# Block ends without Pool's descriptor drain, stage loads on two queues, and routing constants kept from the start, in a four-layer language-model tower

## The chip, the cores and the metric

The kernel runs on one core of one Trainium2 chip. The metric is the device time of one execution in microseconds; lower is better. The engines of the core are PE (TensorE, matmul), DVE (VectorE), ACT (ScalarE), POOL (GpSimd) and SP (SyncE, here only an issuer of DMAs). Each has its own instruction stream, and they meet at semaphores. Everything below is f32 unless a type is given.

## The reference

A token tower of four layers over 32 sequences of 128 tokens with 128 features: each layer computes `h = h + attn(layernorm(h))` and `h = h + ffn(layernorm(h))`.

```python
h = w_tok[ids]                                  # [32, 128, 128]
h = h + s4_mixer(layernorm(h))                  # L0: 4 depths x (2 S4 layers + a gated ffn)
h = h + moe_transformer(layernorm(h))           # L0: attention, then 64 experts, top 2
h = h + spike_attention(layernorm(h))           # L1
h = h + attention_and_experts(layernorm(h))     # L1: attention, then 8 experts, top 1
h = h + fractal_attention(layernorm(h))         # L2: one level of attention on this data
h = h + experts(layernorm(h))                   # L2: 8 experts, top 2
h = h + retention(layernorm(h))                 # L3: attention with a decay table and a gate
h = h + experts(layernorm(h)) + shared(layernorm(h))  # L3: 16 experts, top 4, and 2 shared ones
```

Every expert is a two-layer network 128 -> 512 -> 128. A token's rows go to its experts through a table of slots in HBM, and come back through another.

## The kernel before, in words

The kernel is a chain of about twenty **stages**. A stage is a `Stage` object with its own SBUF buffers and semaphores, and holds one `nc.Block()` in which each engine's program is written as a function (`@block.sync`, `@block.tensor`, ...). Four things come at its end. First the block's own end: every engine waits in a barrier, and Pool runs a DRAIN instruction ahead of it. Then `Stage.__exit__` (L95 to L98 of the listing) clears the stage's semaphores (L97: Pool runs a DRAIN and an `EVENT_SEMAPHORE_RANGE_CLEAR`), and a second barrier of all engines follows (L98: each engine has a DRAIN, Pool too). No instruction of the next stage starts ahead of that.

Stage names as they stand in the buffers' names: `s` set-up and tables, `s4k` kernels of the mixer (L251), `l0a` mixer (L742), `l0f_att`, `l1f_att`, `l2l`, `l3a` the four attention stages, all from one function (`Attention.run`, block L1439), `l0f_ex`, `l1f_ex`, `l2f_ex`, `l3f_ex` the expert stages (`stage_experts`, block L2435), `l1p` and `l1s` the spike attention, `l2o` the output of the fractal attention with the routing of layer 2 (L3299), `l3f_sh` the two shared experts (`stage_shared`, L2782), `..._co` stages that only combine.

**An attention stage** works on eight chunks of 512 rows. Its weights and rows of biases are loaded by SP first (L1443 to L1452), then the routing's constants (`Stream.load`, L2074 to L2079: gate weights, `r_iota`, `r_tri`, `r_token`, `r_bias`). Meanwhile PE transposes the first chunk. ACT copies it to `xt` after a wait for all of `w_in`, PE projects q, k and v, and SP then copies one operand, head by head in eight small DMAs, into a block-diagonal buffer `spread` (L1469); the semaphore `placed_by_head` counts them, and PE's first scores (L1531) wait for all eight. Pool has zeroed `spread` before (L1778, L1785). In the routing part DVE's `begin` (L2161) casts `r_tri` to bf16, sets `r_ones`, and makes the tags. Pool scatters every row to its experts' slots by indirect DMAs (L2367), 128 rows in one.

**An expert stage** has a ring of slots. For each block of 256 rows SP loads the rows `xin`, 514 KB of `weights` and the bias `rows` (L2447 to L2449) with one semaphore `loaded[k]` for the three. PE turns the rows (L2463) behind a wait for `loaded[k]`, and its order is turn(0), turn(1), first(0), turn(2), second(0), ... (L2471, L2481). DVE writes the output and Pool sends it back in two indirect DMAs a block (L2600).

**The shared experts** load `w1`, `w2`, `b1` and `b2` on SP under one semaphore, and every engine waits for the four.

Of the kernel before, what the change touches and what calls it, by code (L numbers as in the profile page):

```python
# [17 lines left out]
P = 128  # L18
# [35 lines left out]
class Core:  # L54


    def __init__(self, nc, ctx, ins):
# [5 lines left out]
        self.neg_half = sb("neg_half", [P, B])  # L63

# [56 lines left out]
def stage_setup(core, ids):  # L121

    nc, ins = core.nc, core.ins
    with Stage(core, "set") as st:
        ids_in, const_in, const_set = (st.sem(n) for n in ("ids_in", "const_in", "const_set"))
# [16 lines left out]
def stage_norm(core, name, src=None, dst=None, rows=None):  # L142
# [4 lines left out]
    with Stage(core, name) as st:  # L147
# [5 lines left out]
        with nc.Block() as block:  # L153
# [51 lines left out]
def s4_kernels(core, tables, kf, skip, ids, free, weights):  # L205
# [7 lines left out]
    with Stage(core, "s4k") as st:  # L213
# [17 lines left out]
        ker, ker_t = st.sb("ker", [P, 2, P]), st.sb("ker_t", [P, 2, P])  # L231
# [19 lines left out]
        with nc.Block() as block:  # L251
# [473 lines left out]
def stage_l0_attn(core, tables, kf, skip, weights, u):  # L725
# [4 lines left out]
    with Stage(core, "l0a") as st:  # L730
# [11 lines left out]
        with nc.Block() as block:  # L742
# [600 lines left out]
class Attention:  # L1343
# [32 lines left out]
    def run(self):  # L1376
# [5 lines left out]
        with Stage(core, self.name) as st:  # L1382
            sem = {n: st.sem(n) for n in (
                "w_in", "x_tr", "xt", "q_mm", "q", "k_mm", "k", "v_mm", "v", "cleared", "score", "score_read",
                "max", "exp", "p_tr", "pt", "pv", "rz", "o", "o_tr", "ot", "out_mm", "out", "bo",
                "g_mm", "gate", "ones", "weighted", "summed", "scaled")}
            placed_by_head = [st.sem("placed_even"), st.sem("placed_odd")]
# [25 lines left out]
            loads = len(w) + len(col_names) + len(row_names) + (not softmax)  # L1413
# [3 lines left out]
            if self.route:  # L1417
# [4 lines left out]
                loads += len(self.norm_rows)  # L1422
# [10 lines left out]

            def tile_at(b):
# [4 lines left out]
            with nc.Block() as block:  # L1439
                @block.sync  # L1440
                def _(sp):
                    for i, n in enumerate(self.norm_rows):
                        sp.dma_start(norm_rows[:, i, :], ins[n].partition_broadcast(P)).then_inc(sem["w_in"], 16)  # L1443
                    for n in self.w_names:
# [4 lines left out]
                    for n in row_names:  # L1449
                        sp.dma_start(row[n], ins[n].unsqueeze(0).partition_broadcast(P)).then_inc(sem["w_in"], 16)  # L1450
                    if not softmax:
                        sp.dma_start(decay[:, :, :], ins["decay"]).then_inc(sem["w_in"], 16)  # L1452
                    if route:
                        route.load(sp)
# [4 lines left out]
                    if route:  # L1459
                        sp.wait_ge(route.loaded, 16 * route.loads)  # L1460
# [2044 lines left out]
```

## Time and profile before

| what | value |
|---|---|
| time, median of 3 runs | 3379.4 us (3369.47 to 3380.34) |
| the profiled execution | 3378.78 us, of which the span from first to last instruction is 3376.6 us |
| mean granted clock of TensorE | 0.866 |
| busy share of PE, DVE, POOL, ACT | 74%, 55%, 45%, 36% |

The busy share is over the whole span. The kernel is a chain of stages, so what a change is worth is read inside each stage and at its ends. In the rows, L12 is line 12 of the kernel before; a name with q behind it (POOLq) is the engine's instruction queue, where drains, semaphore instructions and the issue of DMAs stand; "x8" is a count of instructions.

### The profile page before, as it was taken

To read this page: it belongs to the slowest core of one execution; us is meant where nothing else is said; L and a number is where in the kernel's file an instruction comes from. 1 tells how busy PE (TensorE), PEld (TensorE's weight loads), DVE (VectorE), ACT (ScalarE), POOL (GpSimd) and SP (SyncE) were. 2 spreads that over 40 slices of the span, in tenths; PEclk is the share of its full clock that TensorE was granted. 3 is DMA by queue.
4 is the path that set the end of the run, shared out by engine and by line. 5 is a ranking of instruction groups with operands and counts; after the bars stand their busy time and mean duration, and the time that the engine had idled before them with its cause. 6 is when DMAs were issued, how large, how long until landed. Compare 5 with 4: busy or idle time off the path is not lost. (4 is left out here: it accounts for less than half of the span.)

```text
span 3376.6 us, 48465 instructions
## 1 busy us (share of the span) xinstructions
PE 2491.3 (74%) x14025; PEld 1933.5 (57%) x14025; DVE 1846.2 (55%) x5474; ACT 1219.5 (36%) x2765; POOL 1520.3 (45%) x1434
## 2 busy tenths in 40 slices
PE   0089899999969949964669873995245598689993
PEld 0056665756647749961447672674234466469992
DVE  8868889787635631128835614677456466301114
ACT  0134334242456625533236541442011112335551
POOL 4356666675431345542111343343757146505552
PEclk9999999999989969986779886887566777899996
DMA  9699900000000137740000061000144211127775
GB/s 142 129 108 121 94 1 10 0 1 10 1 14 16 33 97 212 213 140 14 13 18 17 22 197 58 13 13 5 50 132 131 66 41 45 52 70 226 222 228 157
DMA packets 301222, 264.53 MB, mean 78 GB/s; under 512 B 49737, under 2 KB 263664, under 8 KB 300785
## 3 DMA queue, kind: packets, MB, share of 16 engines
q1 hardware_dynamic: 273456, 220.30, 30.5%
q0 software_dynamic: 23360, 39.95, 3.7%
q10 hardware_dynamic: 4224, 2.10, 0.2%
q8 instruction: 86, 1.41, 0.2%
q14 instruction: 96, 0.78, 0.1%
HBM read 170.55 MB, written 90.33 MB: 77 GB/s over the span
## 5 line engine op out<-in xcount | busy, mean ns | idle before, releaser
L1292 PE MATMUL l0a_ps_a<-s_zb,l0a_w 128*128 128x512 f32 x512 | 244.3, 603 | 13.6 <-DVE l0a_mid L1161 13.3
L986 POOL TENSOR_TENSOR l0a_spec<-l0a_prods 128x1024 f32<-128x1024 f32 x64 | 166.6, 2604 | 150.0 <-DVE l0a_prods L910 149.9
L2600 POOL DMA_INDIRECT returned<-l3f_ex_yout,l3f_ex_back x158 | 155.2, 982 | 65.7 <-issue 65.3
L1304 PEld LDWEIGHTS l0a_ps_o<-l0a_w,l0a_mid 128*128 128x128 f32 x1024 | 132.1, 191 | 66.0 <-issue 49.5
L2514 ACT ACTIVATE l3f_ex_mid<-l3f_ex_ps_u,l3f_ex_weights 128x256 f32<-128x256 f32 x316 | 124.0, 475 | 108.2 <-PE l3f_ex_ps_u L2471 108.1
L910 DVE TENSOR_TENSOR l0a_prods<-l0a_ps_a,s_kf 128x1024 f32<-128x1024 f32 x128 | 150.6, 1218 | 18.8 <-PE l0a_ps_a L820 9.5
L2531 DVE TENSOR_SCALAR l3f_ex_back<-l3f_ex_xin 128x2 int32<-128x2 f32 x79 | 13.4, 170 | 269.4 <-PE l3f_ex_ps_o L2481 269.4
L2367 POOL DMA_INDIRECT slots_in<-l_staged,l_to x128 | 126.8, 990 | 69.5 <-issue 68.9
L2481 PEld LDWEIGHTS l3f_ex_ps_o<-l3f_ex_weights,l3f_ex_mid 128*128 128x128 f32 x1264 | 153.4, 192 | 4.2
L2481 PE MATMUL l3f_ex_ps_o<-l3f_ex_weights,l3f_ex_mid 128*128 128x128 f32 x1264 | 153.8, 275 | 0.0
L2471 PE MATMUL l3f_ex_ps_u<-l3f_ex_xt,l3f_ex_weights 128*128 128x256 f32 x632 | 151.1, 382 | 0.0
L2600 POOL DMA_INDIRECT returned<-l0f_ex_yout,l0f_ex_back x128 | 125.8, 983 | 53.4 <-issue 52.9
L820 PE MATMUL l0a_ps_a<-l_u,s_dft 128*128 128x512 f32 (+1 forms) x256 | 128.1, 625 | 26.4 <-DVE l_u L898 26.4
L1224 ACT ACTIVATE s_zb<-l0a_ps_a,s_ff_b 128x512 f32<-128x512 f32 x128 | 87.4, 686 | 159.4 <-PE l0a_ps_a L1292 145.2
L833 PEld LDWEIGHTS l0a_ps_t<-s_dft,l0a_spec 128*128 128x128 f32 x1024 | 126.4, 194 | 29.1 <-issue 27.4
L2531 DVE TENSOR_SCALAR l0f_ex_back<-l0f_ex_xin 128x2 int32<-128x2 f32 x64 | 11.1, 174 | 236.6 <-PE l0f_ex_ps_o L2481 236.6
L1292 PEld LDWEIGHTS l0a_ps_a<-s_zb,l0a_w 128*128 128x128 f32 x512 | 89.6, 193 | 86.7 <-issue 67.7
L846 PE MATMUL l0a_ps_o<-s_out_w,l0a_gel 128*128 128x256 f32 (+1 forms) x512 | 126.7, 392 | 16.8 <-DVE l0a_z L920 16.8
L1304 PE MATMUL l0a_ps_o<-l0a_w,l0a_mid 128*128 128x128 f32 x1024 | 134.6, 276 | 6.1 <-DVE l0a_mid L1161 6.1
L1768 POOL TENSOR_TENSOR l2l_weighted<-l2l_pr,l2l_shifted 128x512 f32<-128x512 f32 x64 | 81.2, 1269 | 119.2 <-ACT l2l_pr L1699 92.7
L1161 DVE SCALAR_TENSOR_TENSOR l0a_mid<-l0a_ps_a,s_ff_b,s_zb 128x512 f32<-128x512 f32 x128 | 95.4, 746 | 69.0 <-ACT s_zb L1224 68.8
L2514 ACT ACTIVATE l0f_ex_mid<-l0f_ex_ps_u,l0f_ex_weights 128x256 f32<-128x256 f32 x256 | 100.5, 475 | 86.8 <-PE l0f_ex_ps_u L2471 52.8
(670 smaller groups left out, 6938.2 us busy)
## 6 DMA issues: line engine op xcount, KB each, us to landing
l3f_ex_weights<-in_L_ffn_packed_dram SPq DMA_DIRECT2D x79, 514.0 KB
l0f_ex_weights<-in_L_ffn_packed_dram SPq DMA_DIRECT2D x64, 514.0 KB
slots_in<-zero SPq DMA_DIRECT2D x1, 24897.0 KB, 217.4
l1f_ex_weights<-in_L_ffn_packed_dram SPq DMA_DIRECT2D x23, 514.0 KB
l3f_ex_xin<-slots_in SPq DMA_DIRECT2D x79, 129.0 KB
slots_in<-zero SPq DMA_DIRECT2D x1, 8256.0 KB, 84.7
l0f_ex_xin<-slots_in SPq DMA_DIRECT2D x64, 129.0 KB
returned<-zero SPq DMA_DIRECT2D x1, 8192.0 KB, 106.9
```

The costliest lines, as they stand in the source:

```text
L820: last = nc.tensor.matmul(self.ps_ri[:, k, m, :], self.dft[:, table, :], flat(chunk(self.u, i & (NCH - 1))), start=True, stop=True)
L833: last = nc.tensor.matmul(self.ps_y[:, k, P * g:P * g + P], self.spec[:, k, m, g, :], self.dft[:, table, :], start=(m == 0), stop=(m == 1))
L846: last = nc.tensor.matmul(self.ps_z[:, g // 2, 2 * P * (g % 2):2 * P * (g % 2) + 2 * P], self.gel[:, k, g, :], self.out_w[:, bass.ds(layer ...
L910: last = self.nc.vector.tensor_tensor(self.prods[:, k, 2 * n:2 * n + 2, :, :], self.ps_ri[:, k, :, :].rearrange("p m (g n) -> p m g n", n= ...
L986: nc.gpsimd.tensor_tensor(self.spec[:, k, :, :, :].rearrange("p m g n -> p m (g n)"), pairs[:, :, 0, :], pairs[:, :, 1, :], ALU.add).then_ ...
L1292: last = nc.tensor.matmul(self.ps_u[:, t, part, :], self.w1[:, col:col + P], self.xt[:, i % 2, :], start=True, stop=True)
L1304: last = nc.tensor.matmul(self.ps_o[:, i % 2, P * g:P * g + P], self.mid[:, i % 2, m, P * g:P * g + P], self.w2[:, m, :], start=(m == 0), ...
L2367: self.nc.gpsimd.indirect_dma_start(self.core.slots_in, bass.IndirectOffsetOnAxis(self.r.to[:, b, k:k + 1], 0), self.staged[:, j % self.ch ...
L2471: last = nc.tensor.matmul(ps_u[:, k % 2, m // 2, BS * (m % 2):BS * (m % 2) + BS], w1s[:, k, P * m:P * m + P], xt[:, k % 2, :], start=True, ...
L2481: last = nc.tensor.matmul(ps_o[:, k % 2, P * t:P * t + P], mid[:, k % 2, m, P * t:P * t + P], w2s[:, k, m, :], start=(m == 0), stop=(m == ...
L2514: last = nc.scalar.activation(mid[:, k % 2, m, :], ps_u[:, k % 2, m // 2, BS * (m % 2):BS * (m % 2) + BS], func, bias=b1s[:, k, m:m + 1])
L2600: nc.gpsimd.indirect_dma_start(core.returned[0:last_row + 1, :], bass.IndirectOffsetOnAxis(back[:, k, t:t + 1], 0), yout[:, k, t, :], None ...
```

## The change

Each block is opened with `no_gpsimd_drain=True`. `iota`, `token`, the bf16 triangle and the bf16 ones are made once in the set-up stage instead of in each of the four routing stages. In an attention stage SP loads only the q, k, v weights and the columns; the other loads go out on ACT's queue under a new semaphore `late_in`. The first chunk's eight placements are shared by SP and ACT, and PE's scores wait for the lower four heads (`placed_low`) and, in the second half, for the upper four (`placed_high`). In an expert stage `loaded[k]` becomes three semaphores, and PE turns rows once they are there. The shared experts' four loads are on two queues with a semaphore each. A small buffer of the mixer (`ker_t`) now lies inside another.

```diff
 # class Core: kept for the whole kernel
+        self.iota, self.token = sb("iota", [P, 1, P]), sb("token", [P, B])
+        self.before_bf, self.ones_bf = sb("before_bf", [P, P], BF16), sb("ones_bf", [P, P], BF16)
 # stage_setup
+                sp.dma_start(tri[:, :], ins["tri"]).then_inc(tri_in, 16)
                 sp.dma_start(core.ident[:, :], ins["ident"]).then_inc(const_in, 16)
-                sp.wait_ge(const_in, 16)
+                sp.dma_start(core.iota[:, :, :], ins["iota_row"].unsqueeze(1)).then_inc(const_in, 16)
+                sp.dma_start(core.token[:, :], ins["token"]).then_inc(const_in, 16)
+                sp.wait_ge(const_in, 48)
                 sp.wait_ge(ids_in, 16)
+            @block.vector
+            def _(dve):
+                nc.vector.memset(core.ones_bf[:, :], 1.0)
+                dve.wait_ge(tri_in, 16)
+                nc.vector.tensor_copy(core.before_bf[:, :], tri[:, :]).then_inc(cast, 1)
+                dve.wait_ge(cast, 1)
 # every block, 14 places
-        with nc.Block() as block:
+        with nc.Block(no_gpsimd_drain=True) as block:
 # Attention.run
+            loads = len(first_w) + len(col_names)
+            late_loads = len(late_w) + len(row_names) + (not softmax) + len(self.norm_rows)
+            def place_head(eng, c, h):
+                own = slice(HD * h, HD * h + HD)
+                done = (placed_low if h < UNIT else placed_high)[c % 2]
+                eng.dma_start(spread[own, c % 2, h, :], moving[own, c % 2, :]).then_inc(done, 16)
 ...
-                        for h in range(HEADS):
-                            own = slice(HD * h, HD * h + HD)
-                            sp.dma_start(spread[own, c % 2, h, :], moving[own, c % 2, :]).then_inc(placed_by_head[c % 2], 16)
+                        for h in range(HEADS if c else UNIT):
+                            place_head(sp, c, h)
 ...
-                        if g == 0 and half == 0:
-                            pe.wait_ge(placed_by_head[c % 2], 16 * HEADS * (c // 2 + 1))
+                        if g == 0:
+                            pe.wait_ge((placed_high if half else placed_low)[c % 2], 16 * UNIT * (c // 2 + 1))
 ...
 # Attention.run, ACT, behind q, k and v of chunk 0
+                    act.wait_ge(sem["k" if softmax else "q"], 1)
+                    act.wait_ge(sem["cleared"], 1)
+                    for h in range(UNIT, HEADS):
+                        place_head(act, 0, h)
 # Stream.begin, DVE
-        dve.wait_ge(self.loaded, 16 * self.loads)
-        nc.vector.tensor_copy(self.before_bf[:, :], self.tri[:, :])
-        nc.vector.memset(self.ones_bf[:, :], 1.0)
 # stage_experts
                 def turn(g, k):
-                    pe.wait_ge(loaded[k], 16 * per * (g // RING + 1))
+                    pe.wait_ge(x_in[k], 16 * (g // RING + 1))
 ...
                 def first(g, k):
+                    pe.wait_ge(w_in[k], 16 * (g // RING + 1))
                     pe.wait_ge(x_t, g + 1)
 # stage_shared, SP
-                sp.dma_start(w1s[:, :, :], w1.rearrange("s p f -> p s f")).then_inc(loaded, 16)
-                sp.dma_start(w2s[:, :, :, :], w2.rearrange("s (m p) d -> p s m d", p=P)).then_inc(loaded, 16)
-                sp.dma_start(b1s[:, :, :], b1.rearrange("s p m -> p s m")).then_inc(loaded, 16)
-                sp.dma_start(b2s[:, :, :], b2.partition_broadcast(P)).then_inc(loaded, 16)
-                sp.wait_ge(loaded, 64)
+                for k in range(S):
+                    sp.dma_start(w1s[:, k, :], w1[k]).then_inc(w1_in, 16)
+                sp.dma_start(b2s[:, :, :], b2.partition_broadcast(P)).then_inc(b2_in, 16)
+                sp.wait_ge(w1_in, 16 * S)
 # stage_shared, ACT
+                act.dma_start(b1s[:, :, :], b1.rearrange("s p m -> p s m")).then_inc(b1_in, 16)
+                act.dma_start(w2s[:, :, :, :], w2.rearrange("s (m p) d -> p s m d", p=P)).then_inc(w2_in, 16)
+                act.wait_ge(b1_in, 16)
```

What the option does to the built program: with it the block's end holds no DRAIN of Pool. The clear behind it (now L99) keeps Pool's DRAIN, and so does the second barrier (now L100), whose text is not touched.

The first place is the start of the attention stage of layer 0 on SP. Before, SP issues twelve loads (the first of the two `norm_rows` stands ahead of these rows) and then the placements of all chunks:

```order
37 L1443 DMA l0f_att_norm_rows<-in_L_ffn_ln_b_dram 128x128
38 L1445 DMA l0f_att_w<-in_L_ffn_wq_dram 128x128
39 L1445 DMA l0f_att_w<-in_L_ffn_wk_dram 128x128
40 L1445 DMA l0f_att_w<-in_L_ffn_wv_dram 128x128
41 L1445 DMA l0f_att_w<-in_L_ffn_wo_dram 128x128
42 L1448 DMA l0f_att_cols<-in_L_ffn_ln_g_dram 128x1
43 L1448 DMA l0f_att_cols<-in_L_ffn_ln_b_dram 128x1
44 L2074 DMA l0f_att_r_w<-in_L_ffn_wr_dram 128x64
45 L2075 DMA l0f_att_r_iota<-in_iota_row_dram 128x128
46 L2076 DMA l0f_att_r_tri<-in_tri_dram 128x128
47 L2077 DMA l0f_att_r_token<-in_token_dram 128x32
48 L1469 DMA l0f_att_spread<-l0f_att_kt 16x512 x64
```

Of the change, the same place on SP:

```order
39 L1465 DMA l0f_att_w<-in_L_ffn_wq_dram 128x128
40 L1465 DMA l0f_att_w<-in_L_ffn_wk_dram 128x128
41 L1465 DMA l0f_att_w<-in_L_ffn_wv_dram 128x128
42 L1468 DMA l0f_att_cols<-in_L_ffn_ln_g_dram 128x1
43 L1468 DMA l0f_att_cols<-in_L_ffn_ln_b_dram 128x1
44 L1454 DMA l0f_att_spread<-l0f_att_kt 16x512 x60
```

Five loads are left on SP, three routing constants are gone, and four of the 64 placements have moved. On ACT the same stage of the change now begins like this; before, ACT's first row in the stage was the copy to `xt`, and no DMA stood on ACT:

```order
280 L1674 DMA l0f_att_w<-in_L_ffn_wo_dram 128x128
281 L2111 DMA l0f_att_r_w<-in_L_ffn_wr_dram 128x64
282 L1682 DMA l0f_att_norm_rows<-in_L_ffn_ln_g_dram 128x128
283 L1682 DMA l0f_att_norm_rows<-in_L_ffn_ln_b_dram 128x128
284 L1693 ACTIVATE l0f_att_xt<-l0f_att_ps_m,l0f_att_cols 128x512
285 L1717 COPY l0f_att_qt<-l0f_att_ps_m 128x512
286 L1715 ACTIVATE l0f_att_kt<-l0f_att_ps_m 128x512
287 L1454 DMA l0f_att_spread<-l0f_att_kt 16x512 x4
288 L1693 ACTIVATE l0f_att_xt<-l0f_att_ps_m,l0f_att_cols 128x512
```

Four loads stand ahead of the first copy, and four placements ahead of the copy of chunk 1.

The second place is DVE in `l2o`, where the routing of layer 2 begins. Before:

```order
2211 L2165 CAST l2o_r_before<-l2o_r_tri 128x128
2212 L2166 MEMSET l2o_r_ones 128x128
2213 L2168 TENSOR_SCALAR l2f_tags<-l2o_r_token 128x32 x2
2214 L2169 MEMSET l2o_r_run 128x4
2215 L2358 COPY l2o_staged<-l2f_tags 128x8 x8
2216 L3398 TENSOR_TENSOR h<-l2o_ps_o,h 128x512
2217 L619 BN_STATS l2o_stats<-h 128x6 x4
```

Of the change:

```order
2223 L2199 TENSOR_SCALAR l2f_tags<-token 128x32 x2
2224 L2200 MEMSET l2o_r_run 128x4
2225 L2391 COPY l2o_staged<-l2f_tags 128x8 x8
2226 L3438 TENSOR_TENSOR h<-l2o_ps_o,h 128x512
2227 L632 BN_STATS l2o_stats<-h 128x6 x4
```

The cast and the fill are gone, and the tags are made from `token`, which needs no wait in this stage.

## Rows read from the trace of the kernel before

**Rows 1.** The page, part 1: busy time, share of the span, instructions

```profile
PE 2491.3 (74%) x14025; PEld 1933.5 (57%) x14025; DVE 1846.2 (55%) x5474; ACT 1219.5 (36%) x2765; POOL 1520.3 (45%) x1434
```

**Rows 2.** `l3f_ex`: stretch, us, busy PE, PEld, DVE, ACT, POOL, clock, DMA share, GB/s

```profile
3011.40:3329.40 318.00, 297.42 (x2054) 279.89 (x2054) 39.10 (x158) 153.33 (x395) 170.08 (x237) 0.97 0.70 207
```

**Rows 3.** Instructions of a line, around block ends: durations in ns, start in us

```profile
L1439 POOLq DRAIN  x1: 5283/5283/5283, 1231.8 to 1231.8; - x1
...
L2435 POOLq DRAIN  x1: 2022/2022/2022, 1493.7 to 1493.7; - x1
...
L1439 POOLq DRAIN  x1: 2675/2675/2675, 1950.4 to 1950.4; - x1
...
L2435 POOLq DRAIN  x1: 3818/3818/3818, 2057.1 to 2057.1; - x1
...
L3299 POOLq DRAIN  x1: 5297/5297/5297, 2448.2 to 2448.2; - x1
...
L2435 POOLq DRAIN  x1: 6437/6437/6437, 2620.4 to 2620.4; - x1
...
L2435 POOLq DRAIN  x1: 4463/4463/4463, 3324.6 to 3324.6; - x1
```

**Rows 4.** Indirect DMAs of Pool in two stages, `l0f_att` and `l3f_ex`

```profile
L2367 POOL DMA_INDIRECT slots_in<-l0f_att_staged,l0f_to x64: 966/972/1473, 1076.8 to 1229.2; - x64
...
L2600 POOL DMA_INDIRECT returned<-l3f_ex_yout,l3f_ex_back x158: 971/984/1002, 3031.1 to 3322.3; - x158
```

**Rows 5.** Other block ends: Pool's drain, and the engine that came last

```profile
L251 POOLq DRAIN  x1: 20213/20213/20213, 146.2 to 146.2; - x1
L251 ACTq DRAIN  x1: 8/8/8, 178.3 to 178.3; - x1
...
L1439 POOLq DRAIN  x1: 7702/7702/7702, 2863.0 to 2863.0; - x1
L1439 DVEq DRAIN  x1: 17/17/17, 2888.1 to 2888.1; - x1
...
L2782 POOLq DRAIN  x1: 3972/3972/3972, 2954.6 to 2954.6; - x1
L2782 DVEq DRAIN  x1: 10/10/10, 3011.1 to 3011.1; - x1
```

**Rows 6.** Pool at the clear (L97) and the second barrier (L98), all 21

```profile
L97 POOLq DRAIN  x21: 60/98/149, 6.2 to 3376.2; - x21
...
L98 POOLq DRAIN  x21: 34/34/173, 6.4 to 3376.4; - x21
```

**Rows 7.** The timeline at the start of `l0f_att`: start, duration (us), [idle before <-releaser]

```profile
977.62 0.43 SPq L1448 DMA_DIRECT2D l0f_att_cols<-in_L_ffn_ln_b_dram  x1
...
979.74 0.78 ACT L1663 ACTIVATE l0f_att_xt<-l0f_att_ps_m,l0f_att_cols 128x512 f32<-128x512 f32 x1 [7.32 <-DMA l0f_att_cols<-in_L_ffn_ln_b_dram]
...
985.07 5.05 SPq L1469 DMA_DIRECT2D l0f_att_spread<-l0f_att_kt  x8
...
991.52 2.08 PE L1531 MATMUL l0f_att_ps_s<-l0f_att_spread,l0f_att_qt 128*128 128x512 f32 x2 [6.11 <-DMA l0f_att_spread<-l0f_att_kt]
```

**Rows 8.** The timeline where three other attention stages start: `l1f_att`, `l2l`, `l3a`

```profile
1706.95 2.07 PE L1502 MATMUL l1f_att_ps_m<-l1f_att_xt,l1f_att_w 128*128 128x512 f32 x2 [7.49 <-ACT l1f_att_xt L1666]
...
2109.14 2.08 PE L1502 MATMUL l2l_ps_m<-l2l_xt,l2l_w 128*128 128x512 f32 x2 [4.97 <-ACT l2l_xt L1666]
...
2633.75 5.85 SPq L2649 DMA_DIRECT2D l3a_y<-returned  x8
```

**Rows 9.** The timeline where `l0f_ex` starts

```profile
1244.55 0.69 PE L2463 MATMUL l0f_ex_ps_t<-ident,l0f_ex_xin 128*128 128x128 f32 x2 [29.23 <-DMA l0f_ex_rows<-in_L_ffn_rows_dram]
...
1247.07 1.49 PE L2471 MATMUL l0f_ex_ps_u<-l0f_ex_xt,l0f_ex_weights 128*128 128x256 f32 x3
```

**Rows 10.** The timeline in `l2o` and at the start of `l3f_sh`

```profile
2340.47 0.68 DVE L3398 TENSOR_TENSOR h<-l2o_ps_o,h 128x512 f32<-128x512 f32 x1
...
2896.03 4.53 PE L2806 MATMUL l3f_sh_ps_u<-l_xt,l3f_sh_w 128*128 128x512 f32 x6 [20.26 <-DMA l3f_sh_b<-in_L_ffn_se_b_dram]
```

More of the change, by code:

```diff
@@ L152, in stage_norm @@
             "stats_done", "var_done", "rstd_done", "rows_in", "centred"))
-        with nc.Block() as block:
+        with nc.Block(no_gpsimd_drain=True) as block:
             if rows:
@@ L249, in s4_kernels @@
         by_pair = lambda ap: ap.rearrange("p (d n) -> p d n", n=PAIR)
-        with nc.Block() as block:
+        with nc.Block(no_gpsimd_drain=True) as block:
             @block.gpsimd
@@ L741, in stage_l0_attn @@
         ff.later = s4.later = LaterKernels(core, st, tables, kf, skip, dft, ring, own, ps_t, s4.spec_done)
-        with nc.Block() as block:
+        with nc.Block(no_gpsimd_drain=True) as block:
             @block.sync
@@ L1830, in _ @@
                         source.scale(dve, 1)
-                    dve.wait_ge(sem["w_in"], 16 * loads)
                     def copy_v(c):
                         dve.wait_ge(sem["v_mm"], c + 1)
+                        if c == 0 and late_loads:
+                            dve.wait_ge(sem["late_in"], 16 * late_loads)
                         if c >= 2:
@@ L2419, in stage_experts @@
         ps_u = st.ps("ps_u", [P, 2, 2, 512])
[L2420 removed]
+        x_in = [st.sem(f"x_in{k}") for k in range(RING)]
+        w_in = [st.sem(f"w_in{k}") for k in range(RING)]
+        rows_in_sem = [st.sem(f"rows_in{k}") for k in range(RING)]
         stored = [st.sem(f"stored{k}") for k in range(RING)]
@@ L2433, in late @@
             return not isinstance(i, int) or i >= n
-        with nc.Block() as block:
+        with nc.Block(no_gpsimd_drain=True) as block:
             @block.sync
@@ L2690, in stage_combine @@
         stored = st.sem("stored")
-        with core.nc.Block() as block:
+        with core.nc.Block(no_gpsimd_drain=True) as block:
             @block.sync
@@ L2885, in stage_l1_attn @@
             source = Combine(core, s1, r, add=core.x)
-            with nc.Block() as block:
+            with nc.Block(no_gpsimd_drain=True) as block:
                 @block.sync
@@ L3025, in stage_l1_attn @@
             NU = 2 * B
-            with nc.Block() as block:
+            with nc.Block(no_gpsimd_drain=True) as block:
                 @block.sync
@@ L3223, in stage_l2_attn @@
             ready = s0.sem("ready")
-            with nc.Block() as block:
+            with nc.Block(no_gpsimd_drain=True) as block:
                 @block.vector
@@ L3250, in l2_level_end @@
         log_done, chain, total_done, all_done = (st.sem(n) for n in ("log_done", "chain", "total_done", "all_done"))
-        with nc.Block() as block:
+        with nc.Block(no_gpsimd_drain=True) as block:
             @block.scalar
@@ L3298, in l2_out @@
         sc = route.sc
-        with nc.Block() as block:
+        with nc.Block(no_gpsimd_drain=True) as block:
             @block.sync
```

94 lines of the change are left out of this document (54 added, 40 removed).

## The prediction

> **What bounds the kernel now.** I read the busy table first: PE is busy for 74% of the span [rows 1], so about a quarter of the time PE is waiting. The table by stretch then shows that no engine bounds everything: in `l3f_ex` PE is busy 297.4 of 318.0 us [rows 2], while in other stages PE waits much more. Inside a stretch like `l3f_ex` a finer semaphore can only help where PE still waits, at its start. The rest of PE's idle time is spread over stage ends and stage starts, and so is this change. So I read two things more: Pool's drains at each block's end, and the first ten to twenty microseconds of each stage in the timeline.
>
> **Block ends.** Seven stages end with Pool: its last indirect DMA is issued, a DRAIN runs, and only then the barrier lets the engines go. These drains take 5.28, 2.02, 2.68, 3.82, 5.30, 6.44 and 4.46 us [rows 3], 30.0 together, and nothing lies beside them. What sets their length? `l0f_att` issued 64 indirect DMAs and its drain took 5.28 us, 82.5 ns for each; `l3f_ex` issued 158 and took only 4.46 [rows 3, 4], so beyond some number Pool has reclaimed part of the list under way. I take it that the drain walks a list of indirect DMAs not yet given back. Three stages end with another engine: in `l3a` the drain (7.70 us, begun at 2863.0, of which the first 1.04 waited for a vector instruction) is over long before DVE's at 2888.1; in `l3f_sh` the 3.97 us begun at 2954.6 are over long before 3011.1; in `s4k` (begun at 146.2, 20.21 long) Pool was still computing for most of it, and by the same 82.5 ns its 32 indirect DMAs cost 2.6 us at the end, before the 178.3 at which ACT arrived [rows 5]. These hidden walks are 6.7 + 4.0 + 2.6 = 13.3 us. In the other blocks Pool issues no such DMA in the stage, and a drain there has nothing to give back.
>
> **The option removes one of three drains.** After the block's end, Pool has a second DRAIN at L97 and a third at L98. In the kernel before they take 98 and 34 ns at the median, 173 at most [rows 6]. That is cheap because the first one has already done the walk. In the change the first is gone and the other two are still in the program. So I expect the next drain, at L99 or L100, to do the walk: it costs the same, stands behind the first barrier, and still ahead of the second, for which all engines wait. The 30.0 us then move by less than a microsecond and give 0. The hidden ones get worse: where Pool was early, it now waits in the first barrier without having walked, and walks when the others have arrived. That is **+13.3 us**. Lower bound 0 (Pool gives its list back while it stands waiting, or the drain left does not walk), upper bound 13.3.
>
> **Starts of attention stages.** In `l0f_att` the first `xt` waits for `cols`, the eighth load; its issue began at 977.62 and the copy began at 979.74, 2.12 us later [rows 7]. SP's issues stand 0.47 us apart. With five loads ahead instead of eight, the fifth begins at 974.0 + 4 x 0.47 = 975.9, and `xt` can begin at 978.0: 1.7 us gained. Then come the placements: eight issues take 5.05 us, 0.63 each, and the scores wait for the last [rows 7]. Four on SP and four on ACT take 2.5 us: 2.5 gained, if the two queues issue beside each other. Sum 4.2. ACT is free for this: it waits for scores then, and four placements (2.5 us) ahead of its copy of chunk 1 stand beside PE's wait. In `l1f_att` before, `xt` waits for ten loads of SP; now only `q` waits, for five: the fifth begins 1.9 us after 1698.35 and q can begin at 1702.4 instead of 1706.95 [rows 8]: 4.5 gained, and 2.5 from the placements, less 0.1 for ACT's own seven issues ahead: 6.9. In `l2l` one load fewer stands ahead, and the drop to the fifth load gives 2103.3 + 1.9 + 2.1 = 2107.3 instead of 2109.14 [rows 8]: 1.9, and 2.5: 4.4. In `l3a` the fetch of `y` begins at 2633.75, behind 13 loads [rows 8]; behind five it begins 3.7 us earlier, of which I take 3.0, as the 512 KB decay table now goes out beside it, and 2.6 for the placements: 5.6. Sum **-21.1 us**. Bounds: without any gain from the second queue 21.1 - 10.1 = 11.0; and half of that, 5.5, if the late loads on ACT's queue hold up the early ones.
>
> **Expert stages.** PE's first turn waits for the bias rows, the third load of the slot (1244.55), the second turn likewise, and first(0) runs at 1247.07 [rows 9]. In the change first(0) needs the weights of slot 0 and the rows of slot 1, not the bias rows of slot 1. These rows stand in the queue ahead of 514 KB of weights of slot 1, so I take that they land about 1.2 us ahead of what was waited for: 1.3 gained in `l0f_ex`. In the other three (the same pair of rows) SP reads a register for each slot and its slots stand 2.8 us apart, and the step from the rows of slot 1 to its last load is longer: 2.2, 2.4 and 3.1. Sum **-9.0 us**, bounds 4 and 11. Later blocks give nothing: PE is busy 94% [rows 2].
>
> **Smaller ones.** In `l2o` DVE's cast waited for `r_token`, and tags and copies ran up to the first add of `h` at 2340.47 [rows 10], while PE's first product had ended at about 2337.3. Now nothing stands ahead: **-2.5** (0.5 to 3). In `l3f_sh` PE starts at 2896.03 behind four loads of 1.16 MB together [rows 10]; now it needs `w1`, which shares the DMA engines with `w2` on the other queue: **-1.0** (0 to 3). The set-up stage loads two 64 KB tables and 16 KB more, and its DVE casts one of them: two more issues of 0.47 and the longer landing: **+1.3** (0.5 to 3). `ker_t` changes no order that I can see: 0. Each block's end has a DRAIN and a semaphore instruction apart where one instruction did both: tens of ns at 21 ends, 0.
>
> **The sum.** -21.1 - 9.0 - 2.5 - 1.0 = -33.6, and 13.3 + 1.3 = 14.6 against it: **-19.0 us**. The profiled execution took 3378.8, 0.6 under the median of the runs, so 3359.8, say 3360.
>
> **The rivals.**
>
> (B) The drains vanish: the DRAIN at L99 or L100 is of a kind that does not walk. For it: both took under 0.2 us in all 21 stages; against it: they always stood behind a drain that had walked. Then 30.0 is gained and 13.3 not lost: 3359.8 - 43.3 = 3316.5.
>
> (C) The drains move and the second queue brings no time: placements 0, and loads ahead of q worth half. Then -5.5 - 9.0 - 2.5 - 0 = -17.0 against 14.6: 3376. For it: the last of eight placements lands 1.4 us after its issue, so a part is not issue time; against it: the scores wait for issues in rows 7. Beside it stands a rule: the Trainium skill, page "DMA: Bandwidth & Descriptors", section "Issuing engines are not separate DMA queues", says that DMAs started from several engines run on the same 16 DMA engines, and that several issuers only save the sequencer's time, usually small beside the DMA. By that rule, with issue time counted as small, the placements' 10.1 us would be gone and the time 3370. Here the issue time was 5.05 of the 6.45 us between the first issue and the scores, so the trace is against "small" in this place.
>
> (D) The slower side: both drains that are left walk the list in full, the one at L99 without emptying it. Then each of the ten places pays 82.5 ns per entry twice: another 43.3 us, 3403. It would be slower than before from the point where the second walk costs 44% of the first (19.0 of 43.3), and by more than can be measured from 67%. For it: the drain at L97 belongs to another instruction (a reset) and takes up to 149 ns against 34. Against it: in rows 6 neither walks once the block's drain has been there.
>
> **How the numbers follow.** Forecast (the drains move, the starts gain) 0.66, B 0.14, C 0.12, D 0.05, and 0.03 for something else, as a granted clock that differs in stages which now wait less. The forecast's own range is 3345 to 3371: 39 from the starts at their better bounds, hidden walks at 5 and set-up at 0.5 give 3345; two thirds of the starts' gain against the full 14.6 gives 3371. What can be told from no change is 0.3%, 10.1 us: below 3369.3 is faster, above 3389.5 slower. Faster: nearly all of the first case (0.62), B, a little of the rest: 0.77. Same: the rest of the first and most of C: 0.17. Slower: 0.06. The range takes in B and most of C: 3312 to 3377.
>
> **What would show it.** At L100 (or L99) Pool's DRAIN should take 5.3 us in `l0f_att` and 6.4 in `l2f_ex`, as it did at the block's end; in `s4k`, `l3a` and `l3f_sh` 2.6, 6.6 and 4.0, with all engines idle beside it. If it stays under 0.2, B holds; if both are long, D. The first scores of `l0f_att` should come 13.3 us after the stage's start instead of 17.5, those of `l1f_att` 12.6 instead of 19.5; SP and ACT should each show four placements at the same time. If SP's still stand one behind ACT's, C holds. first(0) in `l0f_ex` should come 1.3 us earlier. The prediction is wrong if Pool gives its list back in the barrier's wait, if `late_in` comes so late that v or the routing waits for it, or if ACT's seven issues delay the first copy.

## The result

The change made the kernel faster by 2.2%: 3300.8 us (median of 4 runs, 3295.1 to 3302.2) against 3375.2 us (4 runs), ratio 0.9781, 95% interval 0.9770 to 0.9793. The forecast was 3360, range 3312 to 3377: the sign was right, the size four times too small. The profiled execution took 3302.2 us, 76.6 less than the one before.

The page after, part 1, answers to [rows 1]; the row of `l3f_ex` by stretch to [rows 2]:

```profile
PE 2478.9 (75%) x14025; PEld 1928.4 (58%) x14025; DVE 1845.5 (56%) x5468; ACT 1217.8 (37%) x2765; POOL 1519.8 (46%) x1434
```

```profile
2943.50:3253.20 309.70, 297.51 (x2054) 280.10 (x2054) 39.06 (x158) 153.02 (x395) 170.06 (x237) 0.99 0.72 212
```

PE, ACT and Pool run as many instructions as before and DVE six fewer; `l3f_ex` is 8.3 us shorter with PE's 297.5 us unchanged. So what went was mostly waiting. PE's 12.4 us less are a matter of the granted clock: in `l2l` PE is busy 11.8 us less at 0.95 instead of 0.87, in `l3a` 6.7 less at 0.76 instead of 0.74, elsewhere a little more. The first question is where the drains are. In the change, the instructions of the clear (now L99) and of the second barrier (now L100), all stages; they answer to [rows 6]:

```profile
L99 POOLq DRAIN  x21: 55/92/140, 7.4 to 3300.0; - x21
...
L100 POOLq DRAIN  x21: 34/40/52, 7.6 to 3300.2; - x21
```

None is longer than 0.14 us. The instructions at the end of `l0f_att`'s block, which answer to the first of [rows 3], have no DRAIN any more, only a branch and the barrier's semaphores, 0.3 us in all:

```profile
L1461 POOLq COMPARE_BRANCH  x1: 38/38/38, 1232.5 to 1232.5; - x1
L1461 POOLq EVENT_SEMAPHORE  x2: 17/17/17, 1232.7 to 1232.8; - x2
```

The walks of [rows 3] did not move to these two lines; they are gone. The start of `l0f_att` in the timeline, for [rows 7]; the stage's first load was issued at 977.01:

```profile
978.81 0.43 SPq L1468 DMA_DIRECT2D l0f_att_cols<-in_L_ffn_ln_b_dram  x1
...
982.38 0.78 ACT L1693 ACTIVATE l0f_att_xt<-l0f_att_ps_m,l0f_att_cols 128x512 f32<-128x512 f32 x1 [7.01 <-DMA l0f_att_cols<-in_L_ffn_ln_b_dram]
...
987.65 2.52 ACTq L1454 DMA_DIRECT2D l0f_att_spread<-l0f_att_kt  x4
987.72 2.74 SPq L1454 DMA_DIRECT2D l0f_att_spread<-l0f_att_kt  x4
...
991.87 2.08 PE L1548 MATMUL l0f_att_ps_s<-l0f_att_spread,l0f_att_qt 128*128 128x512 f32 x2 [3.37 <-DMA l0f_att_spread<-l0f_att_kt]
```

The two queues do issue four placements each beside one another, and the scores start 14.9 us after the first load instead of 17.5. But `xt` ran 3.57 us after the issue of its last load, not 2.12. The same in `l1f_att`, for [rows 8]: `q` waits for the load issued at 1694.18, 4.24 us.

```profile
1694.18 0.42 SPq L1468 DMA_DIRECT2D l1f_att_cols<-in_L_ffn_bk_dram  x1
...
1698.42 2.04 PE L1517 MATMUL l1f_att_ps_m<-l1f_att_xt,l1f_att_w 128*128 128x512 f32 x2 [5.15 <-DMA l1f_att_cols<-in_L_ffn_bk_dram]
```

For [rows 9] and [rows 10]: first(0) of `l0f_ex`, 7.4 us after the stage's first load instead of 9.0, and the first product of `l3f_sh`, 4.0 us after it instead of 6.6:

```profile
1241.11 2.34 PE L2506 MATMUL l0f_ex_ps_u<-l0f_ex_xt,l0f_ex_weights 128*128 128x256 f32 x5
...
2828.25 6.09 PE L2842 MATMUL l3f_sh_ps_u<-l_xt,l3f_sh_w 128*128 128x512 f32 x10 [17.43 <-DMA l3f_sh_w<-in_L_ffn_se_w_dram]
```

Stage by stage (us from one clear to the next; "drain" is the walk at its end before), with three runs of the next section beside them:

| stage | before | change | difference | drain before | drains gone alone | expert semaphores alone | starts alone |
|---|---|---|---|---|---|---|---|
| `l0f_att` | 263.8 | 256.3 | -7.4 | 5.3 | 262.3 | 268.0 | 265.1 |
| `l1f_att` | 255.7 | 247.9 | -7.7 | 2.7 | 250.9 | 254.0 | 249.3 |
| `l2l` | 213.6 | 206.7 | -6.8 | | 213.6 | 212.3 | 205.9 |
| `l2o` | 127.7 | 121.1 | -6.6 | 5.3 | 122.5 | 127.6 | 126.2 |
| `l2f_ex` | 173.3 | 151.9 | -21.5 | 6.4 | 165.8 | 158.0 | 172.3 |
| `l3a` | 261.6 | 250.3 | -11.3 | (hidden) | 260.8 | 253.1 | 253.5 |
| `l3f_ex` | 318.0 | 309.7 | -8.3 | 4.5 | 313.0 | 315.0 | 318.3 |

The place that nobody had announced is `l2f_ex`: 21.5 us, of which the drain and the first turn explain 9. The whole stage, before and then in the change (columns as in [rows 2]):

```profile
2453.90:2627.20 173.30, 85.31 (x312) 68.45 (x312) 101.74 (x468) 33.04 (x78) 115.16 (x156) 0.61 0.45 128
```

```profile
2421.40:2573.20 151.80, 89.76 (x312) 71.61 (x312) 103.79 (x468) 32.97 (x78) 113.86 (x156) 0.54 0.52 146
```

Before, PE is idle for half of it, and the busiest engine is Pool, with 115.2 of 173.3 us.

### The profile page after: what moved, and what is told of

The parts are those of the page before. It is cut to its first block and busy times, and to the rows that moved or that the text cites. A ratio compares the mean times of both kernels' runs of the same rounds, so it can differ in the third digit from the quotient of the medians.

```text
span 3300.5 us, 48796 instructions
## 1 busy us (share of the span) xinstructions
PE 2478.9 (75%) x14025; PEld 1928.4 (58%) x14025; DVE 1845.5 (56%) x5468; ACT 1217.8 (37%) x2765; POOL 1519.8 (46%) x1434
```

## The experiments

Times are medians; ratios are to the kernel before in the same batch.

**Drains gone alone.** The kernel before, all 13 blocks with the option:

```diff
-        with nc.Block() as block:
+        with nc.Block(no_gpsimd_drain=True) as block:
```

> The kernel before with the drain option alone, in all 13 blocks. Theory 1 (the DRAIN inside the semaphore clear drops Pool's list of indirect DMAs without walking it, so the walk simply vanishes): the seven exposed drains, 30.0 us, go and nothing comes back: 3375.2 - 30.0 = 3345 us, and Pool's drains at the clear and at the second barrier stay under 0.2 us. Theory 2 (part of the 74 us of the change is a longer-range effect of the drain, for instance Pool's later indirect DMAs getting cheaper or the granted clock rising where the idle gaps are shorter): 3325 to 3335 us. The prediction's own account (the walk moves to the next drain): 3388 us.

Measured: 3346.7 us, ratio 0.9923 (0.9893 to 0.9953), 26.7 less. That is theory 1 (3345). Pool's drains at the second barrier, all stages, of this kernel:

```profile
L98 POOLq DRAIN  x21: 34/40/52, 6.2 to 3344.3; - x21
```

**Drains back.** The changed kernel with the old block ends:

```diff
-        with nc.Block(no_gpsimd_drain=True) as block:
+        with nc.Block() as block:
```

> The changed kernel with Pool's drain back at every block's end. Theory 1: the seven drains that nothing hides come back, 3300.8 + 30.0 = 3331 us; the three hidden ones cost nothing again. Theory 2 (the drain is worth more than its own length): 3340 us or more. If the stage starts and finer semaphores carry less than I think, this run is over 3345.

Measured: 3329.1 us, ratio 0.9865 (0.9834 to 0.9897): 28.3 more than the changed kernel's median. The two directions, 26.7 and 28.3, lie close to the 30.0 that the seven rows of [rows 3] sum to.

**A plain drain behind the first barrier.** Where did the list go? One DRAIN put where the prediction had expected the walk:

```diff
         if self.sems and a[0] is None:
+            self.nc.gpsimd.drain()
             self.nc.clear_and_free_semaphores(self.sems)
```

> The changed kernel with one plain DRAIN of Pool put between the first barrier and the semaphore clear, where all engines wait for it. Theory 1 (the list is still there after the barrier, and it is the clear's DRAIN that drops it): the added drain walks the list in ten stages, 5.3 us in l0f_att and 6.4 in l2f_ex, 2.6 in s4k, 6.6 in l3a, 4.0 in l3f_sh, together 43 us: 3344 us. This is the number that the prediction's account gave to the walk, at the place where it put it. Theory 2 (Pool gives its list back while it waits in the barrier): in s4k, l3a and l3f_sh the added drain is under 0.2 us, and the time is 3300.8 + 30.0 = 3331. Theory 3 (the list is gone in any case once no drain stands ahead of the barrier): 3301.

Measured: 3349.8 us, ratio 0.9927 (0.9902 to 0.9952), 49 more than the change. The ten added drains sum to 43.4 us; the other 6 are not explained. The added drain (L99 of this kernel) behind the barrier of `s4k`, `l0f_att`, `l2o`, `l2f_ex`, `l3a` and `l3f_sh`:

```profile
L99 POOLq DRAIN  x1: 2672/2672/2672, 180.5 to 180.5; - x1
...
L99 POOLq DRAIN  x1: 5283/5283/5283, 1238.0 to 1238.0; - x1
...
L99 POOLq DRAIN  x1: 5297/5297/5297, 2436.5 to 2436.5; - x1
...
L99 POOLq DRAIN  x1: 6437/6437/6437, 2593.6 to 2593.6; - x1
...
L99 POOLq DRAIN  x1: 6730/6730/6730, 2852.7 to 2852.7; - x1
...
L99 POOLq DRAIN  x1: 3972/3972/3972, 2981.1 to 2981.1; - x1
```

These are to the nanosecond the durations of [rows 3] (5283, 5297, 6437) and [rows 5] (3972), and 2.67 and 6.73 where the prediction had worked out 2.6 and 6.7 for the walks hidden in longer drains. So the list is still there after the barrier, in `l3f_sh` even 58 us after the last indirect DMA: waiting does not empty it. In the changed kernel only the clear's own DRAIN and its semaphore clear stand between this place and the short plain DRAIN of L100. One of the two drops the list, unwalked, in at most 0.14 us for the DRAIN and 0.37 for the clear, which took up to 0.35 before as well; which one it is stays open. Theories 2 and 3 fall.

A short DRAIN at L100 could also mean that the list is left standing. The expert stages speak against that. In `l0f_ex` and `l3f_ex`, the two stages with more than 114 indirect DMAs, Pool pauses once ahead of an indirect DMA, for 2.07 us, and it is the 114th of the stage. In `l0f_ex`, in the kernel before and in the change:

```profile
1468.03 0.97 POOL L2600 DMA_INDIRECT returned<-l0f_ex_yout,l0f_ex_back  x1 [2.07 <-issue]
```

```profile
1461.70 0.97 POOL L2636 DMA_INDIRECT returned<-l0f_ex_yout,l0f_ex_back  x1 [2.07 <-issue]
```

Had the 32 entries of `s4k` and the 64 of `l0f_att` been left on the list in the change, the 114th entry would have been the stage's 18th DMA. The pause did not move, and none came in `l2f_ex`: the list was empty when the stage began. The shorter walks of [rows 3] fit in with this: by 82.5 ns an entry (an estimate from `l0f_att`) 2.02 us for 128 DMAs and 4.46 for 158 leave out about 104 entries in either stage. In the stages that end with Pool nothing is lost with the list, as Pool waits there by semaphore (`stored`, `wrote`) until its DMAs have landed, ahead of the block's end.

**Expert semaphores alone.** The kernel before with a semaphore for each of a slot's three loads:

```diff
-                    pe.wait_ge(loaded[k], 16 * per * (g // RING + 1))
+                    pe.wait_ge(x_in[k], 16 * (g // RING + 1))
...
                 def first(g, k):
+                    pe.wait_ge(w_in[k], 16 * (g // RING + 1))
...
                 def output(g, k):
+                    dve.wait_ge(rows_in_sem[k], 16 * (g // RING + 1))
```

> The kernel before with only the three semaphores per slot in the expert stages. Theory 1 (the expert stage of layer 2 runs at the pace of its six-slot loop, from a slot's release over its three loads to its rows being turned, and not at Pool's pace; the wait that no longer takes in the last load shortens the loop): l2f_ex loses 15 us (2.4 at its start, 12.6 over its 39 blocks), the other three 1.5, 2.2 and 3.9 at their starts: 3375.2 - 22.6 = 3353 us. Theory 2 (l2f_ex got faster through the granted clock or through the drain): only the starts, 9 us: 3366 us.

Measured: 3352.3 us, ratio 0.9943 (0.9921 to 0.9965), 21.0 less; `l2f_ex` fell by 15.4. Theory 1. What set the pace there can be read in the timeline: Pool's rstd instruction (it makes the layernorm's factor, once in each block) of one block after another, and the turn of a slot behind the issue of its rows. First the kernel before, from the middle of the stage (the rows issued at 2542.69 are turned at 2547.53):

```profile
2540.58 0.74 POOL L2607 TENSOR_TENSOR l2f_ex_rs<-l2f_ex_ve,neg_half 128x2 f32<-128x2 f32 x1
2544.38 0.77 POOL L2607 TENSOR_TENSOR l2f_ex_rs<-l2f_ex_ve,neg_half 128x2 f32<-128x2 f32 x1
2548.30 0.74 POOL L2607 TENSOR_TENSOR l2f_ex_rs<-l2f_ex_ve,neg_half 128x2 f32<-128x2 f32 x1
2551.70 0.75 POOL L2607 TENSOR_TENSOR l2f_ex_rs<-l2f_ex_ve,neg_half 128x2 f32<-128x2 f32 x1
```

```profile
2542.69 0.39 SPq L2447 DMA_DIRECT2D l2f_ex_xin<-slots_in  x1
...
2547.53 0.44 PE L2463 MATMUL l2f_ex_ps_t<-ident,l2f_ex_xin 128*128 128x128 f32 x2 [2.62 <-DMA l2f_ex_rows<-in_L_ffn_rows_dram]
```

Then the changed kernel:

```profile
2500.83 0.74 POOL L2643 TENSOR_TENSOR l2f_ex_rs<-l2f_ex_ve,neg_half 128x2 f32<-128x2 f32 x1
2504.23 0.74 POOL L2643 TENSOR_TENSOR l2f_ex_rs<-l2f_ex_ve,neg_half 128x2 f32<-128x2 f32 x1
2507.63 0.74 POOL L2643 TENSOR_TENSOR l2f_ex_rs<-l2f_ex_ve,neg_half 128x2 f32<-128x2 f32 x1
```

```profile
2501.06 0.39 SPq L2481 DMA_DIRECT2D l2f_ex_xin<-slots_in  x1
2503.39 0.29 PEld L2497 LDWEIGHTS l2f_ex_ps_t<-ident,l2f_ex_xin 128*128 128x128 f32 x2 [1.02 <-DMA l2f_ex_xin<-slots_in]
```

Before, blocks come at distances of 3.8, 3.9 and 3.4 us, and a slot's turn 4.8 us after its rows were issued, released by the bias rows. After, every block takes 3.4, and the turn comes 2.3 us after the issue. Over the stage, first rstd to last, 142.9 us became 130.0 for 38 steps.

**Eight slots**, in the changed kernel and then in the kernel before:

```diff
-RING = 6
+RING = 8
```

> The changed kernel with eight slots instead of six in the expert stages. Theory 1 (l2f_ex runs at the pace of its slot loop: latency of a slot's way divided by the number of slots): its 3.7 us a block fall toward the next bound; Pool's busy time is 113.9 us of 151.8, so l2f_ex falls by 10 to 25 us and the others stay: 3276 to 3291 us. Theory 2 (Pool or DVE sets the pace there): 3301 us, with two more loads at the start that change nothing.

Measured: 3294.4 us, ratio 0.9775 (0.9747 to 0.9802), which overlaps the change's own interval; `l2f_ex` 151.3 against 151.9. Theory 2: with the finer semaphores 3.4 us is Pool's own pace (0.74 for rstd, 0.20 for the instruction behind it, 1.03 and 0.97 for the two indirect DMAs, and gaps of 0.17 and 0.30 ahead of these), and more slots give nothing. That left open what had held the stage before.

> The kernel before with eight slots instead of six in the expert stages. Eight slots gave nothing in the changed kernel, where Pool's idle time ahead of its rstd instruction had already fallen to 0.5 us in 130; before the change it was 26.4. Theory 1 (before the change l2f_ex ran at the pace of its slot loop, from a slot's release to its last load, and the finer wait cut that loop until Pool's pace became the bound): more slots do the same for the old wait, and l2f_ex falls by 12 us or more; the others stay: 3361 us. Theory 2 (the finer wait helped in another way, by letting PE take up turn(g + 1) and first(g) out of the loads' order, whatever the number of slots): l2f_ex stays at 173 us: 3374.

Measured: 3359.4 us, ratio 0.9949 (0.9929 to 0.9969), 18.9 less in the medians; `l2f_ex` 159.1, 14.2 less. Pool's rstd instructions in this kernel, with the old single semaphore:

```profile
2519.99 0.75 POOL L2607 TENSOR_TENSOR l2f_ex_rs<-l2f_ex_ve,neg_half 128x2 f32<-128x2 f32 x1
2523.38 0.77 POOL L2607 TENSOR_TENSOR l2f_ex_rs<-l2f_ex_ve,neg_half 128x2 f32<-128x2 f32 x1
2526.81 0.74 POOL L2607 TENSOR_TENSOR l2f_ex_rs<-l2f_ex_ve,neg_half 128x2 f32<-128x2 f32 x1
```

The same 3.4 us, reached with two more slots instead of an earlier turn. So the loop over six slots was the bound, and the change cut its latency. (In the profile the mixer and `l3a` were shorter too, by 5.3 and 6.6 us, where nothing was changed, and `l0f_att` 4.0 longer; see the last section.)

**Starts alone.** The changed kernel with drains and the single slot semaphore put back:

```diff
-                    pe.wait_ge(x_in[k], 16 * (g // RING + 1))
+                    pe.wait_ge(x_in[k], 16 * 3 * (g // RING + 1))
```

> The changed kernel with Pool's drains back and one semaphore for the three loads of a slot again, so what is left are the starts of the attention stages, the constants, and the shared experts. Theory 1 (the parts add up): first scores 2.7, 4.8, 3.9 and 4.7 us earlier, l2o 1.3, l3f_sh 2.7, set-up 1.2 the other way: 18.9 us, 3375 - 19 = 3356 us. Theory 2 (they are worth more than their starts, by the granted clock in l2l and l3a): 3345. The prediction's sum for this part was 23.3 (21.1 + 2.5 + 1.0 - 1.3): 3352.

Measured: 3353.5 us, ratio 0.9921 (0.9899 to 0.9943), 24.8 less in the medians. Both theories lie near; the interval (19 to 34 us) doesn't tell them apart. The three parts multiply to 0.9923 x 0.9943 x 0.9921 = 0.9788, and the change measured 0.9781: the parts add up.

**Late loads on SP.** The changed kernel with ACT's late loads issued by SP behind the early ones and behind the fetch of `y`:

```diff
                     if source:
                         for c in range(source.AHEAD):
                             source.fetch(sp, c)
+                    for n in late_w:
+                        sp.dma_start(w[n][:, :], ins[n]).then_inc(sem["late_in"], 16)
+                    ...
                     sp.wait_ge(sem["w_in"], 16 * loads)
...
-                    for n in late_w:
-                        act.dma_start(w[n][:, :], ins[n]).then_inc(sem["late_in"], 16)
-                    ...
```

> The changed kernel with the late loads of the attention stages on SP, behind the early ones (and behind the fetch of y in l3a) instead of on ACT. After the change the last early load landed 3.6 us after its issue in l0f_att (four late loads beside it) and 4.2 in l1f_att (seven), 2.2 in l2l (one), where the prediction had 2.1. Theory 1 (the late loads on the other queue share the DMA engines with the early ones and hold them up): the early ones land 2.1 us after the issue again, so l0f_att starts its scores 1.5 us earlier, l1f_att 2; 3300.8 - 3.5, and 1 more in l3a: 3296 us. Theory 2 (it is not the other queue but what these loads are, columns of 4 bytes): no gain, 3301, or slower where DVE's v and the routing wait for loads that SP now issues later: 3303.

Measured: 3290.8 us, ratio 0.9759 (0.9738 to 0.9780). The timeline of `l1f_att`, last early load and `q`; and the fetch of `y` in `l3a` with its first use:

```profile
1695.57 0.43 SPq L1468 DMA_DIRECT2D l1f_att_cols<-in_L_ffn_bk_dram  x1
...
1697.82 2.04 PE L1527 MATMUL l1f_att_ps_m<-l1f_att_xt,l1f_att_w 128*128 128x512 f32 x2 [2.92 <-DMA l1f_att_cols<-in_L_ffn_bk_dram]
...
2574.41 5.98 SPq L2685 DMA_DIRECT2D l3a_y<-returned  x8
2578.38 2.31 DVE L2710 SCALAR_TENSOR_TENSOR h<-l3a_y,l2f_gates,h 128x128 f32<-128x128 f32 x8 [12.52 <-DMA l3a_y<-returned]
```

In the changed kernel, `l3a` reads:

```profile
2576.09 7.61 SPq L2685 DMA_DIRECT2D l3a_y<-returned  x8
2582.99 2.31 DVE L2710 SCALAR_TENSOR_TENSOR h<-l3a_y,l2f_gates,h 128x128 f32<-128x128 f32 x8 [15.46 <-DMA l3a_y<-returned]
```

The last early load is used 2.25 us after its issue instead of 4.24, and `y` 4.0 us after the fetch begins instead of 6.9. First scores come 1.7, 2.2, 0.4 and 2.9 us earlier than in the change, 7.2 together. The total is lower by 10, but its interval overlaps that of the change; the starts are what is shown. Theory 1: loads beside them on the second queue hold up those on the first. The Trainium skill, page "DMA: Bandwidth & Descriptors", section "Issuing engines are not separate DMA queues", says that both run on the same 16 DMA engines, and that only the issuing time is saved; the 4.24 us with the second queue and 2.25 without it agree.

**Eight placements on SP.** No placement on ACT; PE still waits for half the heads at a time:

```diff
-                        for h in range(HEADS if c else UNIT):
+                        for h in range(HEADS):
...
-                    for h in range(UNIT, HEADS):
-                        place_head(act, 0, h)
```

> The changed kernel with the first chunk's eight placements all on SP again; the scores still wait for the lower four heads and then for the upper four. Theory 1 (a placement costs the 0.63 us of its issue, and the two queues issue beside each other): the upper four are issued 2.5 us later in each of four attention stages; but PE needs only the lower four for its first half of the scores, which takes about 1 us, so 1.5 us a stage are lost: 3300.8 + 6 = 3307 us. Theory 2 (the half-heads wait alone already gives all): 3301. Theory 3 (the prediction's term, 2.5 a stage): 3311.

Measured: 3293.5 us, ratio 0.9749 (0.9724 to 0.9775), so not slower. First scores come 14.3, 14.2, 12.9 and 24.9 us after the first load, against 14.9, 14.8, 13.1 and 24.9 in the change. In `l2l` of this kernel eight issues take as long as they did before, and PE begins after 3.9 us of them:

```profile
2090.59 5.01 SPq L1454 DMA_DIRECT2D l2l_spread<-l2l_kt  x8
...
2094.48 2.08 PE L1548 MATMUL l2l_ps_s<-l2l_spread,l2l_qt 128*128 128x512 f32 x2 [3.51 <-DMA l2l_spread<-l2l_kt]
```

Theory 2: the wait for half the heads gives the 2.5 us by itself.

**Wait for all heads.** The changed kernel, with the placements on two queues:

```diff
-                        if g == 0:
-                            pe.wait_ge((placed_high if half else placed_low)[c % 2], 16 * UNIT * (c // 2 + 1))
+                        if g == 0 and half == 0:
+                            pe.wait_ge(placed_low[c % 2], 16 * UNIT * (c // 2 + 1))
+                            pe.wait_ge(placed_high[c % 2], 16 * UNIT * (c // 2 + 1))
```

> The changed kernel with PE waiting for all eight placements ahead of a chunk's scores, as before. Theory 1 (placements of later chunks are made long before they are needed; of the first chunk both halves land together): l0f_att, l1f_att and l2l unchanged, 1 us more in l3a, where ACT places 1 us later than SP: 3302 us. Theory 2 (in l2l and l3a, where PE was seen waiting for spread at later chunks too, the last placements of every chunk are on the path): 1 to 2.5 us a chunk more over up to eight chunks in each: 3310 to 3335 us, and it would explain why l2l gained 6.8 us where its start gives 4.4.

Measured: 3301.7 us, ratio 0.9782 (0.9765 to 0.9800). The total is the change's, theory 1; first scores are unchanged but in `l3a` (27.3 against 24.9). So in three stages either of the two, the second queue or the wait for half the heads, gives the 2.5 us, and both together give no more; in `l3a` it takes the wait for half. One stage differs in another way. `l2l` by stretches of 25 us, two of them, in this kernel and then in the change (columns as in [rows 2]):

```profile
2135.00:2160.00 25.00, 25.00 (x124) 18.65 (x124) 18.78 (x42) 11.15 (x21) 10.20 (x9) 0.80 0.05 12
2185.00:2210.00 25.00, 25.00 (x129) 18.65 (x130) 18.78 (x42) 10.77 (x20) 10.14 (x8) 0.82 0.05 12
```

```profile
2135.00:2160.00 25.00, 23.02 (x142) 17.18 (x140) 18.38 (x42) 11.07 (x20) 11.42 (x9) 1.00 0.05 12
2185.00:2210.00 25.00, 22.79 (x141) 17.03 (x139) 18.90 (x43) 10.75 (x20) 11.09 (x9) 1.00 0.05 12
```

With the old wait the granted clock falls to 0.80 (a mean over its two levels, 1.2 and 2.4 GHz), where it otherwise stays at the upper one; PE is busy all the time and gets 124 matmuls done instead of 142. Over `l2l` the mean granted clock was 0.87 or 0.88 in all five kernels that wait for all heads (stage 209.9 to 213.6 us) and 0.94 to 0.96 in all nine that wait for half (205.8 to 207.9).

**The version without ACT's queue.** Late loads and all placements on SP, and then also `w2` of the shared experts on SP behind `w1`:

```diff
-                act.dma_start(w2s[:, :, :, :], w2.rearrange("s (m p) d -> p s m d", p=P)).then_inc(w2_in, 16)
...
+                sp.dma_start(w2s[:, :, :, :], w2.rearrange("s (m p) d -> p s m d", p=P)).then_inc(w2_in, 16)
```

> The changed kernel with the attention stages' late loads and all placements on SP: nothing on ACT's queue there. Theory 1 (the second queue gave nothing that the order of the loads and the wait for half the heads do not give, and the late loads beside the early ones cost 7 us of starts): as the run with the late loads on SP, and the first scores 0.5 us earlier for want of two queues' placements beside each other: 3290 us. Theory 2 (both queues are needed once the starts are short): 3297.

Measured: 3289.9 us (5 runs, 3289.1 to 3297.7), ratio 0.9746 (0.9728 to 0.9764), against 0.9781 (0.9770 to 0.9793) of the change: 11 us under the change and the fastest median of all (the version with only the late loads on SP had 3290.8), with an interval clear of the change's. As expected by theory 1. But the starts explain 7 to 8 us of it; in the profiled executions `l3a` alone is 8.6 us shorter (241.7 against 250.3), and that stage moves as much without an edit, as the next run and the last section show.

> The kernel with nothing on ACT's queue in the attention stages, and w2 of the shared experts on SP behind w1, not beside it on ACT. Theory 1 (two queues share the DMA engines' bandwidth, so w2 held up w1): PE starts up to 1 us earlier in l3f_sh, and w2 is still in time for the second product 8 us later: l3f_sh 119 us instead of 119.9; the total is the other kernel's within what can be told. Theory 2 (no sharing seen at 1 MB): the same start, 4.0 us after the stage's begin.

Measured: 3296.6 us (3288.5 to 3299.5), ratio 0.9752 (0.9734 to 0.9770): the same as the kernel it was made from. PE's first product came 3.7 us after the stage's first load instead of 4.3 (and 4.0 in the change): 0.6 us or less, too little to decide on: the same code gave 3.8 to 4.4 in the other versions.

## Why the prediction was wrong

**The step that failed** is "The option removes one of three drains": that the next DRAIN would do the walk. It made 0 of the 30.0 us of exposed walks and +13.3 of the hidden ones. Measured: the hidden term is 0, and the exposed walks are gained, 26.7 and 28.3 us in the two runs on them (L100 at 0.05 us at most). The price of a walk, its ten places and the sum of 43.3 us were right, as the plain drain behind the barrier showed with 43.4; what was wrong was to take every DRAIN for the same instruction. I had written down the sign of it, that the one at L97 "belongs to another instruction (a reset)", but used it only for the rival that costs more. Rival B, priced at 3316.5, was the mechanism, and it had got 0.14.

**The second failed step** is in "Expert stages": "Later blocks give nothing: PE is busy 94%". That row was of `l3f_ex`, and it holds there. `l2f_ex` is another regime: PE was busy 85 of its 173 us, and the six-slot loop set the pace of 39 blocks. It gave 12.9 us more than the term. The table by stretch showed PE's half-idle stage beforehand; I had read the row of one expert stage for four.

**Right in kind, off in size.** Attention starts: 16.0 us in the first scores (2.7, 4.8, 3.8, 4.7) instead of 21.1, because the late loads on ACT's queue held up the early ones, which the term had only in its lower bound; the 2.1 us from issue to use, taken from the old order, became 3.6 and 4.2. The placements' 10.1 us came, but the reason was half mine: the half-heads wait alone gives them too, in `l3a` only that. The starts of the expert stages I saw: 1.6 in `l0f_ex` for 1.3, 2.2 in `l1f_ex` for 2.2, 3.9 in `l3f_ex` for 3.1. `l3f_sh` gave 2.7 for 1.0, set-up cost 1.2 for 1.3, `l2o` 1.3 beside its drain for 2.5. Each of these is from one profile: from the first load to first(0) `l3f_ex` took 9.5 us in the kernel before and 8.2 in the version with the drains alone gone, whose code is the same there.

**The account.** The forecast was -19.0. Add -30.0 and -13.3 for the walks and -12.9 for `l2f_ex`: -75.2. The shortfall of the attention starts (+5) and the granted clock of `l2l` (about -3, the difference between waiting for all heads and for half) nearly cancel. Measured: -74.5. That the two agree so closely is partly luck. `l3a` fell by 11.3 us, 6.6 more than its start, and that stage fell by 8.5 also where only the expert stages' semaphores were changed; the mixer, `l1p` and `l1s` were 3.8 longer. Neither is explained. The forecast's own list named the sign that decided it, the drains under 0.2 us.

One figure ahead of the prediction is off: the option is set in 13 places of the text, not 14.

## What to carry to other kernels

When a wait is removed and a similar instruction stands behind it, don't assume that it inherits the work: look whether it is of the same kind, and price both answers before giving one of them 0.14. Split a semaphore at the point where a ring's turnaround is on the path, and look for that ring stage by stage: here it was the expert stage whose busiest engine had work for 115 of 173 us, with blocks at uneven distances, and two more slots tested it. And try late loads behind the early ones on the same queue before giving them a queue of their own.

## What the runs showed of the hardware

- A DRAIN of Pool at a block's end, or put ahead of the clear, took about 83 ns for each indirect DMA of the stage where there were 32 to 80, also where all of them had landed long before (48 in 3.97 us, 58 us after the last). With 128 and 158 it took only 2.02 and 4.46 us, and Pool had paused 2.07 us ahead of the 114th. The semaphore clear, whose DRAIN took at most 0.14 us where 32 to 158 such DMAs had been issued, left nothing for the DRAIN behind it and nothing for the next stage.
- Loads issued on a second queue lengthened the time from issue to use of the last load on the first: 2.2 us in the three versions without them, 3.2 to 3.6 with four beside it and 3.3 to 4.4 with seven in the seven versions with them.
- Whether PE waited at one point in each chunk for all eight placements or twice for four moved `l2l`'s mean granted clock from 0.87 to 0.95 at the same work. That it is this wait is shown by the one run that changed only it; why the clock follows is open.
- `l3a` varied between 241 and 251 us in the seven versions of the changed kernel that have no Pool drain, also where its code was the same and its start as early (241.7 and 249.3 us in the last two kernels, at mean granted clocks of 0.78 and 0.75). The mixer varied between 789 and 797 us in the same way, and `l0f_att` took 268 us instead of 264 in two versions of the kernel before whose code is unchanged there. No edit explains either, and a difference of some us between two of these versions is not to be put down to an edit before its stages have been looked at.
